# Exponentials without a rate, one per key-block pair on the diagonal, and another order of the opening loads

## What was changed

The rotation tables of key blocks from the third on are multiplied by the rate when they are loaded: the rate is broadcast over the partitions by four matmuls where one did, and VectorE multiplies the whole table. The exponentials of those keys then have scale 1.0. So a unit on the diagonal that holds under 512 queries (6 of its 8 units; 4 in the first tile) can take both its halves in one exponential, over two adjacent PSUM tiles: 176 units in all. The ring of probabilities has 4 places where it had 3. The opening loads come in another order, at most two of them under way, and the schedule's assumed durations and lags differ, so the order of the instructions differs throughout.

```diff
-NPB = 3
+NPB = 4
+NRAW = 2
+OPENING = [("WL", 0, 0), ("XL", 0), ("WL", 1, 0), ("XL", 1), ("WL", 0, 1), ("XL", 2), ("WL", 1, 1), ("XL", 3),
+           ("WL", 2, 0), ("LL",), ("WL", 2, 1), ("WO",)]
+def joined(u):
+    kind, i, p, kb = UNITS[u]
+    return kind == "key" and first_col(u) > 0 and kb // 4 >= NRAW
...
-    opening = [("WL", 0, 0), ("XL", 0), ("WL", 0, 1), ("XL", 1), ("WL", 2, 0), ("WL", 1, 0), ("XL", 2), ("XL", 3),
-               ("WL", 1, 1), ("WL", 2, 1), ("LL",), ("WO",)]
...
-    fill("LK", (), 300, ("LKE",), "DVE", 200, (("LL",), land))
...
         for a in ts:
             kq(a, 0)
+            vv(a, 0)
         qq(i, 0)
-        for a in ts:
-            vv(a, 0)
+        if i == 0:
+            fill("LK", (), 300, ("LKE",), "DVE", 200, (("load", "LL"), 2000))
...
-        need = [(("KS", 2 * j + n, p // 2), 3000) for n in range(2)]
-        need += [(("VS", 2 * j + n, p // 4), 3000) for n in range(2)]
+        need = [(("KS", 2 * j + n, p // 2), 5000) for n in range(2)]
+        need += [(("VS", 2 * j + n, p // 4), 5000) for n in range(2)]
...
-        put(("QL", P), "SP", 60, (("QS", i, p // 2), 3000), *old)
+        put(("QL", P), "SP", 60, (("QS", i, p // 2), 6000), *old)
...
-    ps = [nc.alloc_psum_tensor(f"ps{n}", [128, 2, 512], F32) for n in range(4)]
+    ps_wide = nc.alloc_psum_tensor("ps_wide", [128, 4, 512], F32)
+    ps = [ps_wide[:, 0:2, :], ps_wide[:, 2:4, :]] + [nc.alloc_psum_tensor(f"ps{n}", [128, 2, 512], F32) for n in (2, 3)]
...
+                    if x in OPENING[2:]:
+                        old = OPENING[OPENING.index(x) - 2]
...
...
-                    pe.matmul(fbank(x)[:, 0:128], rate[:, a, 0:1].broadcast_to([128, 128]), ident_f).then_inc(S["p_rb"], 1)
+                    for tb in range(1 if a < NRAW else 4):
+                        m = pe.matmul(fbank(x)[:, 128 * tb:128 * (tb + 1)], rate[:, a, tb:tb + 1].broadcast_to([128, 128]), ident_f)
+                    m.then_inc(S["p_rb"], 1)
...
-                    a.wait_ge(S["p_s"], sco[u, h])
+                    a.wait_ge(S["p_s"], sco[u, 1 if joined(u) else h])
...
-                    a.activation(out, pS[h][:, :, cols(u)], AF.Exp, scale=scale).then_inc(S["a_exp"], 1)
+                    if joined(u):
+                        a.activation(prob[:, KEYN[u] % NPB, :, :, cols(u)].rearrange("p h d c -> p (h d) c"), ps_wide[:, :, cols(u)], AF.Exp).then_inc(S["a_exp"], 1)
+                    else:
+                        a.activation(out, pS[h][:, :, cols(u)], AF.Exp, scale=scale).then_inc(S["a_exp"], 1)
...
+                        part = ctb[:, t % NXB, :, :]
+                        v.tensor_tensor(part, part, fbank(("RB", t)).unsqueeze(1).broadcast_to([128, 2, TT]), ALU.mult).then_inc(S["d_x"], 1)
```

More of the change, by code:

```diff
@@ L72, in seg_of, with last_exp, last_mask @@
     return SEGN[i, p, kb // 8]
+def joined(u):
+    kind, i, p, kb = UNITS[u]
+    return kind == "key" and first_col(u) > 0 and kb // 4 >= NRAW
+def last_exp(u, h):
+    return ("E", u, 0 if joined(u) else h)
+def last_mask(u, h):
+    return ("M", u, 0 if joined(u) else h)
 def reckon():
@@ L97, in reckon @@
     land = 3000
-    opening = [("WL", 0, 0), ("XL", 0), ("WL", 0, 1), ("XL", 1), ("WL", 2, 0), ("WL", 1, 0), ("XL", 2), ("XL", 3),
-               ("WL", 1, 1), ("WL", 2, 1), ("LL",), ("WO",)]
[L101 to L104, removed]
+    for n, x in enumerate(OPENING):
+        put(x, "POOL", 2700 if x[0] == "LL" else 900, *([(OPENING[n - 1], 0)] if n else []), *([(("load", *OPENING[n - 2]), 100)] if n >= 2 else []))
+        if x[0] != "XL":
+            put(("load", *x), "DMA", {"WL": 7000, "WO": 14000, "LL": 2000}[x[0]], (x, 1000))
     for a in range(NXT):
@@ L108, in reckon @@
             put(("XL", a), "POOL", 1100, *out)
-        put(("load", "XL", a), "DMA", 5600, (("XL", a), 1000))
+        put(("load", "XL", a), "DMA", 7000, (("XL", a), 1000))
         for b in range(4):
@@ L112, in reckon @@
             put(("XS", m), "SP", 60, *([(("ST", m - 2), 100)] if m >= 2 else []))
-            put(("load", "XS", m), "DMA", 1500, (("XS", m), 500))
+            put(("load", "XS", m), "DMA", 1800, (("XS", m), 500))
             put(("ST", m), "DVE", 1500, (("load", "XS", m), 2000))
         put(("CL", a), "SP", 120, *([(("KE", a - NXB, 3, 1), 100), (("RBE", a - NXB), 100)] if a >= NXB else []))
+        put(("load", "CL", a), "DMA", 900, (("CL", a), 500))
         put(("RS", a), "ACT", 600, (("ST", 4 * a + 3), 150))
-    fill("LK", (), 300, ("LKE",), "DVE", 200, (("LL",), land))
     for hf in range(2):
[L120 to L123, removed]
+        for w in (0, 1, 2):
+            fill("CM", (w, hf), 1850, ("CE", w, hf), "DVE", 4400, (("load", "WL", w, hf), 2000))
+    PF = 1850
     def kq(a, g):
         for s in range(2):
-            fill("KP", (a, g, s), 1740, ("KE", a, g, s), "DVE", 1320 if s == 0 else 2200,
-                 (("load", "XL", a), 2000), (("CE", 0, g // 2), 0), (("CL", a), 1500))
+            fill("KP", (a, g, s), PF, ("KE", a, g, s), "DVE", 1320 if s == 0 else 2200,
+                 (("load", "XL", a), 2000), (("CE", 0, g // 2), 0), (("load", "CL", a), 2000),
+                 *([(("RBE", a), -1)] if a >= NRAW else []))
         put(("KS", a, g), "POOL", 2200, (("KE", a, g, 1), 100))
@@ L132, in qq @@
         for s in range(2):
-            fill("QP", (i, g, s), 1740, ("QE", i, g, s), "DVE", 1320 if s == 0 else 2200,
+            fill("QP", (i, g, s), PF, ("QE", i, g, s), "DVE", 1320 if s == 0 else 2200,
                  (("load", "XL", 4 * i + 3), 2000), (("CE", 2, g // 2), 0), (("RBE", 4 * i + 3), -1))
@@ L139, in vv @@
             engine, ns = ("ACT", 600) if a < 8 else ("DVE", 680)
-            fill("VP", (a, tb, hf), 1740, ("VE", a, tb, hf), engine, ns,
+            fill("VP", (a, tb, hf), PF, ("VE", a, tb, hf), engine, ns,
                  (("load", "XL", a), 2000), (("CE", 1, hf), 0), (("RS", a), -1))
@@ L146, in reckon @@
         for a in ts:
-            fill("RB", (a,), 250, ("RBE", a), "DVE", 450, (("RS", a), 150), (("CL", a), land),
-                 more=[(("QE", i - 1, 3, 1), 100)] if i else [])
+            fill("RB", (a,), 300 if a < NRAW else 890, ("RBE", a), "DVE", 450 if a < NRAW else 1700, (("RS", a), 150), (("load", "CL", a), 2000),
+                 *([(("QE", i - 1, 3, 1), 100)] if i else []))
         for a in ts:
             kq(a, 0)
+            vv(a, 0)
         qq(i, 0)
-        for a in ts:
-            vv(a, 0)
+        if i == 0:
+            fill("LK", (), 300, ("LKE",), "DVE", 200, (("load", "LL"), 2000))
+            for hf in range(2):
+                fill("LV", (hf,), 900, ("LVE", hf), "DVE", 900, (("load", "LL"), 2000))
         for g in (1, 2):
@@ L182, in reckon @@
         n = TT - first_col(u)
-        ns = 170 + 1.43 * n
+        ns = 170 + 1.67 * n
         cost = [(("QL", 8 * i + x), land) for x in (range(p, p + 4) if kind == "lat" else [p])]
@@ L194, in reckon @@
         put(("S", u), "PE", len(HALVES[u]) * n * 0.42, *cost)
-        for h in HALVES[u]:
+        for h in (0,) if joined(u) else HALVES[u]:
             more = []
@@ L198, in reckon @@
                 more = [(("A", KEYU[KEYN[u] - NPB]), 100)]
-            put(("E", u, h), "ACT", ns, (("S", u), -1 if HALVES[u] == (0, 1) and h == 0 else 120), *more)
+            put(("E", u, h), "ACT", ns + (1.67 * n if joined(u) else 0) + (100 if kind == "key" and (kb + h) // 4 < NRAW else 0), (("S", u), -1 if HALVES[u] == (0, 1) and h == 0 and not joined(u) else 120), *more)
             before[h] = ("E", u, h)
+            if joined(u):
+                before[1] = ("E", u, 0)
             if kind == "key" and kb >= 16 * i:
-                put(("M", u, h), "DVE", 250, (("E", u, h), 120))
+                put(("M", u, h), "DVE", 500 if joined(u) else 250, (("E", u, h), 120))
         if kind == "key":
-            after = [(("M" if kb >= 16 * i else "E", u, h), 120) for h in (0, 1)]
+            after = [(last_mask(u, h) if kb >= 16 * i else last_exp(u, h), 120) for h in ((0,) if joined(u) else (0, 1))]
             P = 8 * i + p
@@ L221, in reckon @@
         for hf in range(2):
-            fill("OP", (b, hf), 1740, ("OE", b, hf), "DVE", 700, (("load", "WO"), 2000),
+            fill("OP", (b, hf), PF, ("OE", b, hf), "DVE", 700, (("load", "WO"), 2000),
                  *[((("NM", 8 * i + p)), 120) for p in range(NPAIR)], more=[(("XR", b), land)])
@@ L409, in build_nc @@
                 slot_before[x[1], h] = held[h]
-                held[h] = ("E", x[1], h)
+                held[h] = last_exp(x[1], h)
     rot = [x for x in order["DVE"] if x[0] in ("KE", "QE") and x[3] == 1]
@@ L663, in _ @@
                     kind = x[0]
+                    if x in OPENING[2:]:
+                        old = OPENING[OPENING.index(x) - 2]
+                        if old[0] == "XL":
+                            g.wait_ge(S[f"ld_x{old[1]}"], 16)
+                        elif old[0] == "LL":
+                            g.wait_ge(S["ld_l"], 80)
```

(39 more changed lines are left out.)

## The computation

```python
x = x + attn(layernorm(x), Wq, Wk, Wv, lat_k, lat_v, W_lk, W_lv, W_out)   # x is [2, 8192, 1024] f32
x = x + ffn(layernorm(x), Wg, W1, W2, W3)

# attn: 16 heads of 64, RoPE on q and k, 8 latent keys that everyone sees
scores = einsum('bhtd,bhsd->bhts', q, k_full) / 8
scores = where(key in an earlier page of 16 or the own one, or latent, scores, -inf)
out = (softmax(scores) @ v_full) @ W_out
# ffn: top 2 of 8 experts per token, each silu(x W1) * (x W2) @ W3, hidden size 2048
```

## Where the time went without the edit

| what | us |
|---|---|
| median of 3 runs | 2679.03 (2670.69 to 2680.53) |
| the profiled execution's own time | 2679.51 |
| its span on the slowest core, core 0 | 2677.7 |
| spans of the eight cores | 2618.8 to 2677.7 |
| busy over the span: TensorE matmuls, ScalarE, VectorE | 2146.5, 1646.6, 1133.0 |
| 0 to 134: TensorE, VectorE, ScalarE busy | 33.2, 40.3, 1.8 |
| 1138 to 1406: the same | 249.8, 112.0, 236.4 |
| 1406 to 1741: the same | 253.3, 30.0, 326.9 |
| rate-broadcast matmuls (L821), 0 to 260: 8 records | 2.2 |

### One profiled run, no edit

One profiled execution on the slowest core, in us unless ns is written; L12 is line 12 of the kernel. 1 busy time (PEld: TensorE's weight loads), 2 busy tenths in 40 slices (PEclk: granted clock), 3 DMA queues, 4 the chain that ended last, 5 costly groups with the idle time before them and its releaser, 6 DMA issues. The chain is left out here.

```text
span 2677.7 us, 65906 instructions; the slowest of 8 cores (2618.8 to 2677.7 us)
## 1 busy us (share of the span) xinstructions
PE 2146.5 (80%) x28212; PEld 1447.8 (54%) x28220; DVE 1133.0 (42%) x2044; ACT 1646.6 (61%) x1942; POOL 363.9 (14%) x522
## 2 busy tenths in 40 slices
PE   1377848799698898999897777766989999999970
PEld 0134424344344444444444444435989999999970
DVE  1476746634335433344430000044554464346436
ACT  0014627189586697889799999941545555565540
POOL 2011110211000201010110000003211111111105
PEclk8699979999899999999998878986999999999995
DMA  9646776435534436333444222215878888888889
GB/s 167 110 131 202 219 168 184 153 95 125 120 102 131 120 108 148 99 103 108 146 109 123 72 65 72 65 59 130 161 140 143 141 146 138 135 151 142 148 238 302
DMA packets 151184, 362.64 MB, mean 135 GB/s; under 512 B 32496, under 2 KB 47216, under 8 KB 148720
## 3 DMA queue, kind: packets, MB, share of 16 engines
q0 software_dynamic: 72128, 189.57, 37.0%
q1 hardware_dynamic: 78768, 168.86, 21.1%
HBM read 412.66 MB, written 71.57 MB: 181 GB/s over the span
## 5 line engine op out<-in xcount | busy, mean ns | idle before, releaser
L1073 ACT ACTIVATE prob<-ps,rate 128x1024 bf16<-128x1024 f32 (+3 forms) x1280 | 1164.2, 999 | 169.1 <-PE ps L882 150.8
L882 PE MATMUL ps<-qsl,kseg 64*128 64x512 bf16 (+3 forms) x2560 | 435.4, 367 | 143.3 <-ACT prob L1073 119.1
L1388 DVE TENSOR_TENSOR hid<-hid,ps 128x1024 bf16<-128x1024 bf16 x256 | 312.7, 1221 | 317.8 <-ACT hid L1095 317.8
L1095 ACT ACTIVATE hid<-ps 128x1024 bf16<-128x1024 f32 x256 | 262.0, 1023 | 271.4 <-PE ps L1003 271.4
L902 PEld LDWEIGHTS ps<-vseg,prob 128*128 128x128 bf16 x8704 | 319.3, 100 | 151.4 <-issue 104.9
L902 PE MATMUL ps<-vseg,prob 128*128 128x65 bf16 x8704 | 389.9, 198 | 11.4 <-DVE prob L1197 11.2
L882 PEld LDWEIGHTS ps<-qsl,kseg 64*128 64x128 bf16 x2560 | 119.3, 93 | 438.9 <-ACT prob L1073 222.8
L1197 DVE TENSOR_TENSOR prob<-prob,mask_sb 128x256 bf16<-128x256 bf16 x512 | 141.7, 287 | 483.7 <-ACT prob L1073 476.8
L829 PE MATMUL ps<-xb,wk_sb 128*128 128x512 bf16 x1024 | 262.7, 395 | 47.5 <-DVE rot_sb L1180 24.1
L997 PE MATMUL ps<-xtm,ring 128*128 128x0 bf16 x4096 | 273.6, 220 | 22.8 <-DVE xtm L1370 12.8
L1003 PE MATMUL ps<-xtm,ring 128*128 128x0 bf16 x4096 | 273.2, 220 | 0.0
(11 more groups left out here) (156 smaller groups left out, 1402.6 us busy)
## 6 DMA issues: line engine op xcount, KB each, us to landing
ring<-wuvy POOLq DMA_DIRECT2D x192, 512.0 KB, 6.6
vseg<-v_scr SPq DMA_DIRECT2D x160, 260.0 KB, 3.9
kseg<-k_scr SPq DMA_DIRECT2D x160, 256.0 KB, 3.1
xs<-xr SPq DMA_DIRECT2D x64, 512.0 KB, 5.8
v_scr<-vsb POOLq DMA_DIRECT2D x32, 520.0 KB, 4.7
xb<-xt POOLq DMA_DIRECT2D x16, 1024.0 KB, 26.8
k_scr<-rot_sb POOLq DMA_DIRECT2D x128, 128.0 KB, 4.6
x<-xr SPq DMA_DIRECT2D x16, 512.0 KB, 3.6
```

Of the source, the lines that this page charges most:

```text
L882: m = pe.matmul(pS[h][:, hd, cols(u)], kseg[64 * hd:64 * (hd + 1), s % NKV, k0:k0 + 128], qsl[64 * hd:64 * (hd + 1), P % NQS, cols(u)])
L1073: a.activation(out, pS[h][:, :, cols(u)], AF.Exp, scale=scale).then_inc(S["a_exp"], 1)
L1095: a.activation(hid[:, c, h, :, :], ps[2 * (v % 2)][:, :, :], AF.Silu).then_inc(S["a_si"], 1)
L1388: v.tensor_tensor(part, part, ps[2 * (u % 2) + 1][:, :, :], ALU.mult).then_inc(S["d_h"], 1)
```

## Measured

The edit saved 3.3% of the run time.

| | before | after |
|---|---|---|
| median, us | 2679.78 (2670.69 to 2682.48) | 2589.67 (2583.14 to 2592.85) |
| ratio | | 0.9666 (0.9636 to 0.9696) |
| span of the profiled execution, slowest core | 2677.7 (core 0) | 2591.0 (core 3) |
| spans of the eight cores | 2618.8 to 2677.7 | 2550.4 to 2591.0 |

3.3% faster, 90 us; I had said 2652 and at least 2608. Where the time went is read best from the end of each stage: the start of the reciprocal that closes the first head pair, and the last pair of each query tile (medians of the eight cores, us from the first instruction; a tile alone is the difference of two such medians).

A forecast was written before the change was run, and what follows sets the result against it. Bounds: TensorE starved in the opening, TensorE fuller from about 200 to 1400 us, ScalarE from 1406 to 1741. Terms -30 - 15 + 12 + 13 were given as -20 on 2679, about 2657; the deeper ring made it 2652, range 2608 to 2690.

The forecast's parts named there:

- the opening: At the start, later latent product and weights in order of need win back 30 of TensorE's 55 us stop.
- dropping the rate operand: In ScalarE's exponentials, removing the scale operand gains nothing: 1024-wide ones already run at 1.01 us apiece.
- joining: Saves 0.25 us per unit but idles ScalarE 0.5; costs +12 us in the last tile, 48 units, elsewhere nothing.
- TensorE's wait for the queries to be loaded back: Three TensorE waits at the queries' reload, 47.5 us; longer lags in the schedule take back perhaps 15 us.
- The rate broadcasts: Extra broadcast matmuls on TensorE, 0.55 us each, cost at most 23 us; 13 taken.
- The fourth place for probabilities: Deeper ring may loosen some of TensorE's 32 us of waits for ScalarE, moving the forecast from 2657 to 2652.
- the way to the other side: Serialised scores also stall TensorE, 88 us, offset only by the opening's 30 and joining's few; ends near 2710.

## Review

### Why the prediction was wrong, and where it held

The direction held: the kernel became faster, by 90 us (ratio 0.967) where I had forecast 27. What failed was the size of one term and the whole of another: the opening was worth 66 us and not 30, and dropping the rate operand 43 and not nothing. The main cause of the measured saving is these two, and was shown by runs. The opening, put into the kernel before by itself, took it from 2676.0 to 2609.9 us (66 us). Taking the rate out of the exponentials is the other: with it put back as an operand, every engine in the same order, the changed kernel rose from 2589.7 to 2632.5 us (43 us). One exponential per pair of key blocks, which gives the change its name, worked against both: with two exponentials everywhere the kernel took 2542.1 us, 48 less than with joining. These three are single steps from different kernels and need not add up. A chain does: opening -66, the schedule's other numbers +19, rate out of the exponentials with the new tables and the new order -86, joining +47, together -86 on 2676. In the last query tile, where ScalarE sets the pace, the last two nearly cancel: the tile took 509 us with the rate as operand, 472 to 474 with it out, and 510 again with joining.

1. **The opening, forecast -30: mis-sized, -66.** The step said that, once the latent product no longer blocks TensorE for 55 us, the rate of the loads allows 30 us. Taking that block away was not enough: with the latent products alone moved, the kernel stayed at 2674.7 us. TensorE then stopped for 50 us behind VectorE, which waited for stores of 128 KB that took 52.4 us to land. The same engine had issued 11 large loads and some small ones ahead of them, and the last of these landed at about 110 us, just before VectorE went on (110.55). With the new order and at most two loads under way the stores took 11.2 us, and the first pair of heads ended 42 us earlier than before (210.5 against 252.7). I had treated the loads as a rate only, and not as a line that other transfers stand in. Which part of the 66 us comes from the order of the loads and which from the bound of two under way is open. The Trainium skill, "DMA: Bandwidth & Descriptors", section "Two DMAs through the same engine are not ordered", says that within one queue of one DMA engine descriptors start in order. The trace agrees: the stores waited behind loads of their own queue, 52.4 us in the median, while 512 KB loads issued by SyncE landed in 11.4.

2. **Dropping the rate operand, forecast 0: this step failed.** I divided busy time by count, got 1.01 us for a 1024-wide exponential with the operand, and took that as what one without it costs as well. The trace before seems to agree, as its single exponentials of the latent keys, without the operand, last 1.02 us (core 0):

```profile
1578.38 1.02 ACT L1073 ACTIVATE plat<-ps 128x1024 bf16<-128x1024 f32 x1 [0.35 <-PE ps L877]
```

But a single one has no neighbour to overlap. In a full queue, without the operand, it is 0.92 us (44 in 40.46 us), with it 1.01 (46 in 46.34). The 352 of the last tile give 352 x 0.09 = 32 us, and 28 were measured there; 15 more came in the tile before it (430 against 415). The Trainium skill, "ScalarE: Activation LUTs", section "What ACT_TABLE_LOAD costs", says that each per-partition pointer operand adds about 93 ns and that back-to-back activations overlap by about 93; the trace agrees, with 90 ns for the operand and 1.02 us alone against 0.92 in the queue.

3. **Joining, forecast +12: the mechanism was right, the size wrong, +48.** I had said that the next scores can't be written while the joined exponential reads both tiles, 0.5 us of idle ScalarE per unit in the last tile. The gaps were 0.43 to 0.79 us, 15.4 us over 24 units, so 0.64 each. The saving that I set against them, 0.25 us per unit, was that of exponentials with the rate; without it two separate ones overlap better and joining saves 0.05 to 0.13. That is 0.5 us lost per unit, 3.2 per pair; with the longer stop at the change of pair (1.55 us where it is 0.40) most of the 4.8 us by which a pair differs (60.9 against 56.1). Eight pairs are 38 us, and tile 3 took 510 against 472. That it costs nothing elsewhere held in tile 2 (415 against 418) and not in tile 1 (355 against 348); the order of instructions also differs between these two kernels, so the 7 us there are not shown to be joining's own.

4. **TensorE's wait for the queries to be loaded back, forecast -15: the wait fell, the time did not.** Before it was 44 to 49 us on the eight cores, and with the opening alone still 41 to 48; with the schedule's new lags and durations besides, 21 to 25. But those numbers made the kernel 19 us slower (2628.7 against 2609.9); they win in the first query tile (150 us against 165 from the first pair to its end), where the long stop was, and lose 13 us ahead of the first pair and 15 in the second tile (369 against 354). How much each number does is open.

5. **The rate broadcasts, forecast +13: too much.** They are 16.8 us of TensorE's busy time after and were 7.5 before, so 9 more. Three of four now follow another at once, and one takes 0.29 us in the mean (58 of them), where I had counted 0.55. No run isolated them.

6. **The fourth place for probabilities, forecast -5:** with joining undone, 3 places gave 2542.5 us and 4 gave 2542.1. It gives nothing there; with joining it was not tried.

Two sums were off besides: -30 - 15 + 12 + 13 on 2679 is 2659 and not 2657, and the way to the other side (scores and exponentials taking turns in every joined unit, 88 us against the opening's 30 and joining's 12) comes to 2725 and not 2710. Neither bears on the outcome. The turns themselves were real, and cost most in the last tile. Of the 86 us between the kernel without any work on exponentials and the one with the rate folded in and two exponentials, 43 are shown as the operand's by the run in fixed order, which left the joined ones as they were. The rest was not taken apart: the narrower exponentials save as well (an estimate from their pace with and without the rate, 0.06 to 0.09 us each: 8 us for the 96 of the last tile), and the order differs.

### What to carry to other kernels

Read the cost of an instruction in a full queue against others of the same form in a full queue: a lone one hides what overlap gives. Join two instructions only if their source is double-buffered as a whole; otherwise compare the fixed cost saved (here 0.05 to 0.13 us) with one round of refilling (0.43 to 0.79). When bulk loads and small stores share a queue, put the loads in the order of need with a bound on those under way (here the two were tried together), and look for who waits on the small store before moving the instruction that seems to block.

### What the runs showed of the hardware

- A per-partition scale operand cost ScalarE 0.09 us for each 1024-wide exponential in a full queue (1.01 us with it, 0.92 without).
- TensorE's granted clock in the last tile was not the same in all kernels, though the matmuls are the same: a mean of 0.90 of full speed in the changed kernel and 0.97 with two exponentials and no rate operand from the third key block on, so in the first it spent more of the stretch at the lower of its two levels (1.2 and 2.4 GHz). Joining is not what sets this apart, since the kernel before, with two exponentials and the rate, also had 0.90. TensorE was busy 74% of the time in the changed kernel and in the one before, and 77% in the other; in the changed kernel it stood still for up to 1.15 us ahead of the scores of a joined unit. These are the windows views (busy us and count of TensorE's matmuls and weight loads, VectorE, ScalarE, GpSimd, then granted clock, DMA share, GB/s), first the changed kernel, core 3, then two exponentials with 3 places, core 3, then the kernel before, core 3:

```profile
1250.00:1600.00 350.00, 258.81 (x3548) 143.22 (x3545) 37.63 (x114) 316.27 (x336) 9.82 (x16) 0.90 0.31 86
```

```profile
1220.00:1580.00 360.00, 277.27 (x3913) 155.17 (x3912) 49.63 (x139) 347.61 (x403) 10.94 (x18) 0.97 0.34 91
```

```profile
1406.00:1741.00 335.00, 247.90 (x3300) 139.30 (x3301) 31.19 (x99) 328.07 (x349) 0.00 (x0) 0.90 0.23 70
```

What this is worth in time was not isolated; ScalarE limits all three stretches, busy 90%, 97% and 98%.
